# Order of turns, lookups, pair splits and id loads in a DLRM tower kernel on one Trainium2 core

## The chip, the cores and the metric

The kernel runs on one core of one Trainium2 chip. Times are microseconds of device time for one launch. TensorE multiplies matrices into PSUM, VectorE and ScalarE work element by element, GpSimd issues the gathers (indirect DMAs), and SP issues most of the plain DMAs. Each engine runs its own program in order and meets the others at semaphores.

## The reference

26 embedding tables of 128 columns are looked up for 2048 rows of ids. With the dense row that gives 27 vectors per row. All products of two different vectors (351 pairs) are taken, and a three-layer MLP follows:

```python
e = jnp.stack([tbl_0[ids[:, 0]], ..., tbl_25[ids[:, 25]]], axis=1)
combined = jnp.concatenate([r_dense_output[:, None, :], e], axis=1)      # 2048 x 27 x 128
interactions = jnp.einsum('bfd,bgd->bfg', combined, combined)
z = jnp.concatenate([r_dense_output, interactions[:, iu, ju]], axis=1)   # pairs above the diagonal
h = jnp.concatenate([z, r_dense_output], axis=1)                         # 607 columns
h = jnp.maximum(h @ W_top1 + b_top1, 0.0)                                # 512
h = jnp.maximum(h @ W_top2 + b_top2, 0.0)                                # 256
y = h @ W_top3                                                           # 1
```

All inputs are float32. The ids are also given transposed, and the rows of `W_top1` in the order in which the kernel lays out the pairs; both are done ahead of the launch.

## The kernel before

The 2048 rows are 8 chunks of 256, and each chunk is two tiles of 128. A vector reaches the buffer `x` (feature dimension on the partitions, three tile slots) in one of two ways.

*Gathers and turns.* For 17 tables (18 columns with the dense one) GpSimd gathers 128 rows with one indirect DMA per table and tile (L460) into `rows`, two buffers by tile parity. TensorE transposes them in five groups per tile of 4, 4, 4, 4 and 2 (`turn_group`, L474 to L484), and ScalarE or VectorE copies the result to `x`. The gathers of tile t, group q, wait until group q of tile t - 2 has been turned. Tiles 0 and 1 have a sixth group of two.

*Lookups.* Nine small tables (1000 or 1250 rows) lie whole in SBUF, split in a high and a low part. They form five units: (20), (12, 13), (16, 17), (5, 10), (3, 4). SP loads the ids of a unit for the whole chunk to all partitions (`load_ids`, `ids_b`, three buffers). VectorE makes a one-hot of 125 rows for every step (L705, `make_hot`), three steps ahead of TensorE with four buffers, and TensorE multiplies table by one-hot (L497): two products a step for the unit of one table, four for those of two; 8, 8, 8, 8 and 10 steps, 42 a chunk. After a unit's last step ScalarE copies the sums to `x` ("look", `take_lookups`). Chunk 0 takes its tables 3 and 4 by gathers instead and has 32 steps. The last five steps of a chunk (LATE_STEPS) are done in the next chunk's turn.

*Pairs.* Per tile, 64 Gram products (128 instructions) in four banks (L517, `gram_bank`), copied to `cells` half by ScalarE and half by VectorE, then stored to HBM by SP in four DMAs (`store_cells`, L377). When both tiles are stored, 15 DMAs a chunk read the pairs back in the layout of the MLP (`read_pairs`, L332): nine from SP, six from ScalarE ("fetch"). ScalarE rounds them to `x_hi` (`split_input`), VectorE subtracts to get `x_lo` (L732). The dense slice is split the same way (`split_dense`).

*MLP.* Layer one is 48 products (L542), layer two 8 (16 instructions, L548), layer three 2 (4 instructions, L552); ScalarE applies relu and bias, and SP stores y. In the last chunk the split goes slice by slice (`split_slice`).

All engines but GpSimd walk the same list `plan` (L157 to L178) and pick out what is theirs, so the plan is the order of each engine's work. Before the change, chunk c of the middle goes: turns of tile 2c with the five late steps; the first unit of chunk c + 1 around the Gram products of tile 2c, with the fetches of chunk c - 1; the split of chunk c - 1; 8 steps of the second unit; MLP of chunk c - 1 with four steps in it; turns of tile 2c + 1 with most of the 17 remaining steps; Gram products of tile 2c + 1; split of the dense slice. In the last chunk no lookups are left: turns and Gram products of tile 14, MLP 6, then tile 15, then MLP 7. SP also walks the plan: at a "look" it loads the ids for the unit three further on (L475 to L479), waiting first for that unit's one-hots, and at a tile's last Gram bank it stores and reads pairs.

Of the kernel before, what the change touches and what calls it, by code (L numbers as in the profile page):

```python
# [11 lines left out]
P = 128  # L12
# [48 lines left out]
def build(nc, dense, ids, ids_t, tables, W1, b1, W2, b2, W3, scratch, out):  # L61
# [90 lines left out]
    EARLY, MORE = UNIT_STEPS[0], 12  # L152

    def fetches(c):
        return [("fetch", c, k) for k in range(KP)]

    plan = []  # L157
    for c in range(CHUNKS):
        last = c == CHUNKS - 1

        early = [] if last else hot_items(c + 1, 0, EARLY)
        more = [] if last else hot_items(c + 1, EARLY, EARLY + MORE)
        if c == 0:
            plan += spread(turns(0), hot_items(0))
            plan += grams(0) + [("low", 7)] + early + [("low", 8)] + more
# [11 lines left out]
    plan += [("mlp", CHUNKS - 1, 1, m, k) for k in slices for m in range(M1)]  # L177
    plan += mlp(CHUNKS - 1, 2) + mlp(CHUNKS - 1, 3)  # L178
# [14 lines left out]
    with ExitStack() as ctx:  # L193
# [130 lines left out]
        def read_pairs(eng, c, mine):  # L324

            if c:
                eng.wait_ge(x_ready, c)
            for tl in range(TILES):
                eng.wait_ge(stored[tl], 64 * (c + 1))
            of = cells_of(c).rearrange("(k e i) -> e k i", k=BLOCKS, i=FOURS)  # L330
            for k, at, cell, n in mine:
                eng.dma_start(pairs[at:at + n, k, :].rearrange("r (k i) -> r k i", k=BLOCKS),  # L332
                              of[cell:cell + (n - 1) * (F + 1) + 1:F + 1, :, :]).then_inc(
                                  last_up[k] if c == CHUNKS - 1 else pairs_up, 16)

        per_slice = len(lines) // KP
        sp_lines = [line for n, line in enumerate(lines) if n % per_slice < 3]
        act_lines = [line for n, line in enumerate(lines) if n % per_slice >= 3]
# [17 lines left out]
        def _(sp):  # L356
            def load_ids(n):
                c, u = unit_list[n]
                if n >= IDS_BUFS:
                    sp.wait_ge(hot_ready, unit_end(*unit_list[n - IDS_BUFS]))  # L360
                many, step = len(UNITS[u]), UNITS[u][-1] - UNITS[u][0] or 1
                sp.dma_start(ids_b[:, n % IDS_BUFS, 0:many, :],
                             ids_t[UNITS[u][0]:UNITS[u][-1] + 1:step, c * CHUNK:(c + 1) * CHUNK].partition_broadcast(P)).then_inc(
                                 ids_up[n % IDS_BUFS], 16)

# [5 lines left out]
            def store_cells(t):  # L371
                sp.wait_ge(gram_out_a, GBANKS * (t + 1))
                sp.wait_ge(gram_out_v, GBANKS * (t + 1))
                to = cells_of(t // TILES).rearrange("(k f e) -> k f e", k=BLOCKS, f=F)
                for s in range(4):
                    at = s // 2 * HALF + s % 2 * F
                    sp.dma_start(to[t % TILES * 4 + s],  # L377
                                 cells[at:at + F, t % 2, s % 2 * F:(s % 2 + 1) * F, :].rearrange(
                                     "f g i -> f (g i)")).then_inc(stored[t % 2], 16)

# [26 lines left out]
            load_ids(2)  # L407
            for n in range(5, len(hot)):
                load_table(n)
# [159 lines left out]
        def _(act):  # L569
# [15 lines left out]
            def take_lookups(c, u):  # L585
# [15 lines left out]
                last.then_inc(look_out, 1)  # L601

# [54 lines left out]

            for n in range(len(UNITS[0]) + len(UNITS[1])):
                high_part(n)
            for kind, *what in plan:  # L660
# [12 lines left out]
                elif kind == "fetch":  # L673
                    read_pairs(nc.scalar, what[0], [line for line in act_lines if line[0] == what[1]])
                elif kind == "dense_split":
                    split_dense(*what)
                elif kind == "split":
# [9 lines left out]
        def _(dve):  # L687
# [66 lines left out]
            for kind, *what in plan:  # L754
# [14 lines left out]
                elif kind == "split":  # L769
# [36 lines left out]
```

## Time and profile before

| | us |
|---|---|
| median of 3 runs | 431.82 |
| lowest and highest | 426.67 and 434.80 |
| the profiled execution | 429.96 |
| its span, first to last instruction | 428.1 |
| TensorE busy | 346.2 (81%) |
| GpSimd busy | 277.2 (65%) |
| VectorE busy | 218.0 (51%) |
| ScalarE busy | 160.5 (37%) |

The mean granted clock of TensorE is 0.928 of 2.4 GHz. A row of a timeline gives start, duration, engine, line and operation, in square brackets the idle time in front of it and what ended that. A row of the waits says who waited for whom, with the sum in us, the number of waits and the longest. A row of windows gives the length of the stretch, the busy time of each engine with its instructions, and at the end the granted clock, the busy share of the DMA engines and their GB/s. Busy times of TensorE overlap, so the pace is read from starts, not from durations.

### The profile page before, as it was taken

How to read it: one execution, taken by the hardware profiler on the slowest of the kernel's cores; microseconds unless marked ns; L12 is line 12 of the kernel's file. 1: busy time of each engine (PE TensorE's matmuls, PEld its weight loads, DVE VectorE, ACT ScalarE, POOL GpSimd, SP SyncE). 2: the span in 40 equal slices, each digit the busy share in tenths (PEclk: the TensorE clock that was granted, in tenths of full speed). 3: DMA queues.
4: the chain of work that ended last, by engine and by line, in shares of the span. 5: the costliest groups of instructions: out<-in, count | busy, mean ns of one | idle time of the engine just before them, and what ended most of it. 6: DMA issues, size and time to landing. Idle time of an engine off the chain costs nothing.

```text
span 428.1 us, 9812 instructions
## 1 busy us (share of the span) xinstructions
PE 346.2 (81%) x4060; PEld 322.0 (75%) x4060; DVE 218.0 (51%) x446; ACT 160.5 (37%) x282; POOL 277.2 (65%) x284
## 2 busy tenths in 40 slices
PE   0557898759998899949997499966999699949637
PEld 0557897749997889849996499856899599949535
DVE  2567988552575447742575417744177525730210
ACT  2544155312454234412453035421245224532512
POOL 6777777777777777777777756777277775730000
PEclk9999899888999899978999599996999789988969
DMA  6995572573235824563346523465133741240030
GB/s 177 261 227 148 111 214 82 141 158 80 70 107 107 151 57 88 128 138 75 76 109 104 129 63 57 110 136 105 33 89 105 136 101 43 86 102 0 10 62 0
DMA packets 52867, 44.66 MB, mean 104 GB/s; under 512 B 33420, under 2 KB 44948, under 8 KB 52824
## 3 DMA queue, kind: packets, MB, share of 16 engines
q1 hardware_dynamic: 35880, 24.98, 27.8%
q0 software_dynamic: 8832, 18.11, 15.6%
q10 hardware_dynamic: 8112, 0.96, 1.5%
q8 instruction: 32, 0.52, 0.5%
q14 instruction: 11, 0.09, 0.1%
HBM read 38.04 MB, written 5.98 MB: 103 GB/s over the span
## 4 chain that ended last, share of the span: by engine, by line
PE 66%; DMA 12%; POOL 6%; DVE 5%; ACT 4%; issue 4%; ACTq 3%; SPq 0%; DVEq 0%
PE ps_hot L497 28%; PE ps_gram L517 11%; PE ps_mlp L542 11%; DMA pairs<-gram_scratch 8%; PE ps_mlp L548 7%; PE ps_turn L483 6%; POOL rows L460 6%; ACTq L332 3%; DMA rows<-in_tbl,idx 3%; PE ps_mlp L552 2%; ACT x_hi L571 2%; ACT x L571 2%; DVE x_lo L732 2%; DVE onehot L705 2%; DVE tab_lo L691 1%
## 5 line engine op out<-in xcount | busy, mean ns | idle before, releaser
L460 POOL DMA_INDIRECT rows<-in_tbl,idx x276 | 276.3, 1001 | 100.9 <-issue 80.5
L497 PE MATMUL ps_hot<-onehot,tab_hi 125*128 125x256 f32 x588 | 170.1, 319 | 37.5 <-DVE onehot L705 37.4
L705 DVE TENSOR_SCALAR onehot<-ids_b,row_no 125x512 fp32r<-125x512 int32 (+1 forms) x326 | 144.3, 477 | 95.4 <-PE ps_hot L497 93.5
L497 PE MATMUL ps_hot<-onehot,tab_lo 125*128 125x256 f32 x588 | 158.3, 299 | 0.0
L497 PEld LDWEIGHTS ps_hot<-onehot,tab_hi 125*128 125x128 f32 x588 | 121.6, 207 | 43.2 <-DVE onehot L705 38.9
L497 PEld LDWEIGHTS ps_hot<-onehot,tab_lo 125*128 125x128 f32 x588 | 122.3, 208 | 0.2
L517 PE MATMUL ps_gram<-x 128*54 128x54 f32 x2048 | 59.5, 215 | 7.4 <-ACT x L571 3.1
L483 PE MATMUL ps_turn<-ident,rows 128*128 128x128 f32 x292 | 47.2, 280 | 21.8 <-DMA rows<-in_tbl,idx 21.0
L517 PEld LDWEIGHTS ps_gram<-x 128*54 128x54 f32 x2048 | 55.3, 131 | 12.2 <-issue 3.8
L343 DVE COPY cells<-ps_gram 54x432 f32<-54x432 f32 x64 | 39.1, 611 | 48.4 <-PE ps_gram L517 43.6
L571 ACT ACTIVATE x<-ps_turn 128x512 f32<-128x512 f32 (+1 forms) x68 | 45.1, 666 | 39.2 <-PE ps_turn L483 39.0
L571 ACT ACTIVATE x<-ps_hot 128x256 f32<-128x256 f32 (+2 forms) x54 | 33.4, 670 | 61.0 <-PE ps_hot L497 58.0
L483 PEld LDWEIGHTS ps_turn<-ident,rows 128*128 128x128 f32 x292 | 33.1, 142 | 27.2 <-issue 18.3
L571 ACT ACTIVATE cells<-ps_gram 54x432 f32<-54x432 f32 x64 | 33.5, 523 | 48.6 <-PE ps_gram L517 41.9
L542 PE MATMUL ps_mlp<-x_hi,w_hi 117*128 117x256 f32 (+1 forms) x120 | 36.4, 303 | 12.9 <-DVE x_lo L726 8.6
L542 PE MATMUL ps_mlp<-x_lo,w_hi 117*128 117x256 f32 (+1 forms) x120 | 35.8, 298 | 0.0
L542 PE MATMUL ps_mlp<-x_hi,w_lo 117*128 117x256 f32 (+1 forms) x120 | 35.5, 296 | 0.0
L542 PEld LDWEIGHTS ps_mlp<-x_hi,w_hi 117*128 117x128 f32 (+1 forms) x120 | 25.4, 212 | 13.2 <-issue 8.7
L548 PE MATMUL ps_mlp<-hidden,w 128*128 128x256 f32 x128 | 29.0, 380 | 0.2 <-ACT hidden L648 0.2
L648 ACT ACTIVATE hidden<-ps_mlp,bias 128x256 f32<-128x256 f32 x30 | 14.1, 474 | 34.5 <-PE ps_mlp L542 34.5
L548 PEld LDWEIGHTS ps_mlp<-hidden,w 128*128 128x128 f32 x128 | 23.7, 190 | 3.4 <-ACT hidden L648 0.4
L542 PEld LDWEIGHTS ps_mlp<-x_lo,w_hi 117*128 117x128 f32 (+1 forms) x120 | 25.1, 209 | 0.0
(40 smaller groups left out, 128.1 us busy)
## 6 DMA issues: line engine op xcount, KB each, us to landing
ids_b<-in_ids_t SPq DMA_DIRECT2D x31, 256.0 KB, 6.2
gram_scratch<-cells SPq DMA_DIRECT2D x64, 91.1 KB
rows<-in_tbl,idx POOLq DMA_INDIRECT x276, 7.0
pairs<-gram_scratch SPq DMA_DIRECT2D x72, 26.0 KB
x<-in_tbl SPq DMA_DIRECT2D x3, 448.0 KB
ids_b<-in_ids_t SPq DMA_DIRECT2D x8, 128.0 KB, 4.0
rows<-in_r_dense_output SPq DMA_DIRECT2D x16, 64.0 KB
w<-in_tbl SPq DMA_DIRECT2D x2, 448.0 KB
```

The costliest lines, as they stand in the source:

```text
L332: eng.dma_start(pairs[at:at + n, k, :].rearrange("r (k i) -> r k i", k=BLOCKS), of[cell:cell + (n - 1) * (F + 1) + 1:F + 1, :, :]).then_in ...
L343: return copy(cells[mine, t % 2, :, at:at + GB], ps_gram[(GBANKS * t + kb) % 2][mine, 0:GB * TWO].rearrange("p (i c) -> p c i", i=GB))
L460: pool.indirect_dma_start(rows[:, t % 2, row_slot[f], :], None, tables[f - 1], bass.IndirectOffsetOnAxis(ap=idx[:, t, f - 1:f], axis=0)).t ...
L483: last = nc.tensor.transpose(ps_turn[n % 2][:, j, :], rows[:, t % 2, row_slot[f], :], ident[:])
L497: last = nc.tensor.matmul(ps_hot[unit % 2][:, j, :], tab[0:VP, s, :], onehot[0:VP, n % OH_BUFS, j, :], start=(s == 0 and part == 0 and j = ...
L517: last = nc.tensor.matmul(ps_gram[n % 2][half * HALF:half * HALF + TWO, i * TWO:(i + 1) * TWO], two, two, start=True, stop=True)
L542: last = nc.tensor.matmul(ps, w[0:r, k, m * P:(m + 1) * P], of[0:r, k, :], start=k == KD and part == 0, stop=k == KP - 1 and part == 2)
L548: last = nc.tensor.matmul(ps, w2[:, k, m * P:(m + 1) * P], h1[:, k, :], start=k == 0, stop=k == M1 - 1)
L552: last = nc.tensor.matmul(ps[0:1, :], w3[:, k:k + 1], h2[:, k, :], start=k == 0, stop=k == M2 - 1)
L571: return nc.scalar.activation(to, of, ACT.Copy)
L648: last = nc.scalar.activation(h1[:, m, :], ps, ACT.Relu, bias=bias1[:, m:m + 1])
L705: nc.vector.tensor_scalar(onehot[0:VP, n % OH_BUFS, 0:many, :], ids_b[0:VP, unit % IDS_BUFS, 0:many, :], row_no[UNIT_STEPS[u]][0:VP, s:s + ...
```

## The change

What moves in the plan, for a chunk c of the middle (1 to 6):

- The fetches on ScalarE are gone; SP issues all 15 reads of pairs after the last Gram bank of the second tile.
- After the Gram products of tile 2c come 9 more steps (`behind`), then the turns of tile 2c + 1 with four steps, then three steps, ScalarE's half of the split of chunk c - 1, two steps, VectorE's half, two steps, then the MLP with four steps in it, then the last five steps and the Gram products of tile 2c + 1.
- The last chunk: both tiles' turns and Gram products, then split and MLP of chunk 6, then the last split and MLP 7.
- Chunk 0: six steps come before the first turn; the split of W1 comes after the turns of tile 1.
- ScalarE issues the loads of ids: three at its start, then after each copy of a lookup.
- SP's first loads are in another order, and in chunk 0 VectorE makes the low part of the next unit's tables at step 4 of a unit and no longer at step 0 of its own.

The diff, cut to its core:

```diff
+    BEHIND, WITH_TURNS, AHEAD_OF_MLP, IN_MLP = 10, 4, 8, 4
     plan = []
-    for c in range(CHUNKS):
...
-            plan += spread(turns(2 * c)[:-1], hot_items(c, -LATE_STEPS)) + turns(2 * c)[-1:]
-            plan += early[:4] + spread(grams(2 * c), fetches(c - 1)) + early[4:]
-            plan += [("split", c - 1)] + more[:9]
-            plan += mlp(c - 1, 1) + more[9:11] + mlp(c - 1, 2) + more[11:] + mlp(c - 1, 3)
-
-        fill = [] if last else hot_items(c + 1, EARLY + MORE, -LATE_STEPS)
-        plan += spread(turns(2 * c + 1), fill[:-4]) + fill[-4:]
-        plan += spread(grams(2 * c + 1), [] if c else [("w1", k) for k in slices])
-        plan += [] if last else [("dense_split", c)]
-    plan += fetches(CHUNKS - 1) + [("last_split", k) for k in slices]
...
+    for c in range(CHUNKS - 1):
+        late, ahead = hot_items(c, -LATE_STEPS) if c else [], hot_items(c + 1, 0, -LATE_STEPS)
+        early, ahead = ahead[:EARLY + 1], ahead[EARLY + 1:]
+        if c == 0:
+            first = hot_items(0)
+            plan += first[:6] + spread(turns(0), first[6:])
+            plan += grams(0) + [("low", 7)] + early + [("low", 8)]
+        else:
+            plan += spread(turns(2 * c)[:-1], late) + turns(2 * c)[-1:] + early[:4] + grams(2 * c) + early[4:]
+        behind, ahead = ahead[:BEHIND], ahead[BEHIND:]
+        with_turns, ahead = ahead[:WITH_TURNS], ahead[WITH_TURNS:]
+        before_mlp, ahead = ahead[:AHEAD_OF_MLP], ahead[AHEAD_OF_MLP:]
+        in_mlp, ahead = ahead[:IN_MLP], ahead[IN_MLP:]
+        plan += behind + spread(turns(2 * c + 1), with_turns)
+        if c:
+            plan += before_mlp[:4] + [("split_high", c - 1)] + before_mlp[4:6] + [("split_low", c - 1)] + before_mlp[6:]
+            plan += mlp(c - 1, 1) + in_mlp[:2] + mlp(c - 1, 2) + in_mlp[2:] + mlp(c - 1, 3)
+        else:
+            plan += [("w1", k) for k in slices] + before_mlp + in_mlp
+        plan += ahead + grams(2 * c + 1) + [("dense_split", c)]
+    c = CHUNKS - 1
+    plan += spread(turns(2 * c)[:-1], hot_items(c, -LATE_STEPS)) + turns(2 * c)[-1:] + grams(2 * c)
+    plan += turns(2 * c + 1) + grams(2 * c + 1)
+    plan += [("split_high", c - 1), ("split_low", c - 1)] + mlp(c - 1, 1) + mlp(c - 1, 2) + mlp(c - 1, 3)
+    plan += [("last_split", k) for k in slices]
...
@@ sync: first loads, and the walk of the plan
             load_table(0)
-            load_ids(0)
+            load_dense(0)
             load_table(1)
             load_table(2)
-            load_ids(1)
-            load_dense(0)
...
-            load_ids(2)
-            for n in range(5, len(hot)):
+            for n in (5, 7, 6, 8):
                 load_table(n)
...
-                if kind == "look":
-                    n = units_to(*what) + IDS_BUFS
-                    if n < len(unit_list):
-                        load_ids(n)
...
-                        read_pairs(nc.sync, what[0] // TILES, sp_lines)
+                        read_pairs(what[0] // TILES)
@@ scalar
                 last.then_inc(look_out, 1)
+                if unit + IDS_BUFS < len(unit_list):
+                    load_ids(nc.scalar, unit + IDS_BUFS)
...
+            for n in range(IDS_BUFS):
+                load_ids(nc.scalar, n)
...
-                elif kind == "fetch":
-                    read_pairs(nc.scalar, what[0], [line for line in act_lines if line[0] == what[1]])
@@ vector, make_hot
+                if c == 0 and (n == 0 or s == 4 and u + 1 < len(units_of(0))):
+                    for t in UNITS[u + 1 if n else 0]:
+                        low_part(hot.index(t))
                 if s == 0:
-                    if c == 0:
-                        for t in UNITS[u]:
-                            low_part(hot.index(t))
```

## Rows read from the trace of the kernel before

**Rows 1.** The page, part 1: busy us of each engine.

```profile
PE 346.2 (81%) x4060; PEld 322.0 (75%) x4060; DVE 218.0 (51%) x446; ACT 160.5 (37%) x282; POOL 277.2 (65%) x284
```

**Rows 2.** Waits: us in total, times, longest us.

```profile
POOL rows L460 <- issue: 80.5, 264, 0.3
...
PE ps_hot L497 <- DVE onehot L705: 37.4, 16, 7.4
...
DVE x_lo L732 <- ACT x_hi L571: 33.0, 7, 7.0
...
ACT x_hi L571 <- DMA pairs<-gram_scratch: 24.9, 9, 5.6
...
POOL rows L460 <- PE ps_turn L483: 19.3, 11, 7.8
```

**Rows 3.** Timeline of TensorE, the whole span.

```profile
29.07 0.65 PE L483 MATMUL ps_turn<-ident,rows 128*128 128x128 f32 x4 [3.05 <-DMA rows<-in_tbl,idx]
...
78.88 0.69 PE L483 MATMUL ps_turn<-ident,rows 128*128 128x128 f32 x2 [0.59 <-DMA rows<-in_tbl,idx]
...
93.73 0.58 PE L497 MATMUL ps_hot<-onehot,tab_hi 125*128 125x256 f32 x1 [5.13 <-DVE onehot L705]
...
140.67 0.58 PE L497 MATMUL ps_hot<-onehot,tab_hi 125*128 125x256 f32 x1 [2.83 <-DVE onehot L705]
...
293.08 0.58 PE L497 MATMUL ps_hot<-onehot,tab_hi 125*128 125x256 f32 x1 [7.26 <-DVE onehot L705]
...
384.91 0.58 PE L542 MATMUL ps_mlp<-x_hi,w_hi 117*128 117x256 f32 x1 [4.31 <-DVE x_lo L732]
```

**Rows 4.** Windows: one chunk, and the stretch behind its stall.

```profile
268.50:320.00 51.50, 43.16 (x519) 40.39 (x520) 26.14 (x56) 18.25 (x31) 33.60 (x35) 0.93 0.42 94
293.10:297.60 4.50, 4.50 (x22) 4.50 (x23) 3.10 (x7) 0.00 (x0) 3.51 (x4) 0.54 0.21 60
```

**Rows 5.** The chain of work that ended last, in order of time.

```profile
297.58 5.75 PE ps_mlp L542 x48
...
304.29 3.46 PE ps_mlp L548 x16
...
317.03 2.88 PE ps_hot L497 x24
319.91 1.74 PE ps_gram L517 x64
```

**Rows 6.** Timeline of GpSimd: the 55th gather, the longest wait, the last gather.

```profile
76.37 1.02 POOL L460 DMA_INDIRECT rows<-in_tbl,idx  x1 [0.30 <-issue]
...
310.51 0.94 POOL L460 DMA_INDIRECT rows<-in_tbl,idx  x1 [7.84 <-PE ps_turn L483]
...
377.90 0.94 POOL L460 DMA_INDIRECT rows<-in_tbl,idx  x1 [0.30 <-issue]
```

**Rows 7.** Instructions of the tile pairs: min/median/max ns.

```profile
L332 ACTq DMA_DIRECT2D pairs<-gram_scratch x48: 305/420/1607, 83.6 to 411.4; - x48
L571 ACT ACTIVATE x_hi<-pairs x10: 400/842/843, 91.4 to 414.4; 117x768 fp32r<-117x768 f32 x7, 117x256 fp32r<-117x256 f32 x3
L732 DVE TENSOR_TENSOR x_lo<-pairs,x_hi x7: 957/959/959, 92.3 to 383.9; 117x768 fp32r<-117x768 f32 x7
```

**Rows 8.** Instructions of the tile ids_b: min/median/max ns, and landing.

```profile
L362 SPq DMA_DIRECT2D ids_b<-in_ids_t x39: 352/400/2499, 2.2 to 341.5; - x39
...
DMA to landing us min/median/max: 3.4/5.5/8.8
```

**Rows 9.** Timelines of SP, ScalarE and TensorE at the end.

```profile
405.61 1.37 SPq L377 DMA_DIRECT2D gram_scratch<-cells  x4
409.16 3.85 SPq L332 DMA_DIRECT2D pairs<-gram_scratch  x9
...
414.39 0.42 ACT L571 ACTIVATE x_hi<-pairs 117x256 fp32r<-117x256 f32 x1 [0.59 <-DMA pairs<-gram_scratch]
...
413.44 0.55 PE L542 MATMUL ps_mlp<-x_hi,w_hi 128*128 128x256 f32 x1 [8.56 <-DVE x_lo L726]
```

More of the change, by code:

```diff
@@ L151, in build @@
     MLP_GROUPS = M1 + M2 + 1
-    EARLY, MORE = UNIT_STEPS[0], 12
-    def fetches(c):
-        return [("fetch", c, k) for k in range(KP)]
+    EARLY = UNIT_STEPS[0]
+    BEHIND, WITH_TURNS, AHEAD_OF_MLP, IN_MLP = 10, 4, 8, 4
     plan = []
-    for c in range(CHUNKS):
-        last = c == CHUNKS - 1
-        early = [] if last else hot_items(c + 1, 0, EARLY)
-        more = [] if last else hot_items(c + 1, EARLY, EARLY + MORE)
+    for c in range(CHUNKS - 1):
+        late, ahead = hot_items(c, -LATE_STEPS) if c else [], hot_items(c + 1, 0, -LATE_STEPS)
+        early, ahead = ahead[:EARLY + 1], ahead[EARLY + 1:]
@@ L163, in build @@
         if c == 0:
-            plan += spread(turns(0), hot_items(0))
-            plan += grams(0) + [("low", 7)] + early + [("low", 8)] + more
-        else:
-            plan += spread(turns(2 * c)[:-1], hot_items(c, -LATE_STEPS)) + turns(2 * c)[-1:]
-            plan += early[:4] + spread(grams(2 * c), fetches(c - 1)) + early[4:]
-            plan += [("split", c - 1)] + more[:9]
-            plan += mlp(c - 1, 1) + more[9:11] + mlp(c - 1, 2) + more[11:] + mlp(c - 1, 3)
-        fill = [] if last else hot_items(c + 1, EARLY + MORE, -LATE_STEPS)
@@ L173, in build @@
-        plan += spread(turns(2 * c + 1), fill[:-4]) + fill[-4:]
-        plan += spread(grams(2 * c + 1), [] if c else [("w1", k) for k in slices])
-        plan += [] if last else [("dense_split", c)]
-    plan += fetches(CHUNKS - 1) + [("last_split", k) for k in slices]
-    plan += [("mlp", CHUNKS - 1, 1, m, k) for k in slices for m in range(M1)]
-    plan += mlp(CHUNKS - 1, 2) + mlp(CHUNKS - 1, 3)
+            first = hot_items(0)
+            plan += first[:6] + spread(turns(0), first[6:])
@@ L180, in slice_rows @@
+    plan += turns(2 * c + 1) + grams(2 * c + 1)
+    plan += [("split_high", c - 1), ("split_low", c - 1)] + mlp(c - 1, 1) + mlp(c - 1, 2) + mlp(c - 1, 3)
+    plan += [("last_split", k) for k in slices]
+    plan += [("mlp", c, 1, m, k) for k in slices for m in range(M1)] + mlp(c, 2) + mlp(c, 3)
     def slice_rows(k):
@@ L322, in mlp_bank, with load_ids @@
             return ps_mlp[(MLP_GROUPS * c + group_index(layer, m)) % 2][:, 0:CHUNK]
[L324 to L334, printed above, removed]
+        def load_ids(eng, n):
+            c, u = unit_list[n]
+            if n >= IDS_BUFS:
+                eng.wait_ge(hot_ready, unit_end(*unit_list[n - IDS_BUFS]))
+            many, step = len(UNITS[u]), UNITS[u][-1] - UNITS[u][0] or 1
+            eng.dma_start(ids_b[:, n % IDS_BUFS, 0:many, :],
+                          ids_t[UNITS[u][0]:UNITS[u][-1] + 1:step, c * CHUNK:(c + 1) * CHUNK].partition_broadcast(P)).then_inc(
+                              ids_up[n % IDS_BUFS], 16)
         per_slice = len(lines) // KP
-        sp_lines = [line for n, line in enumerate(lines) if n % per_slice < 3]
-        act_lines = [line for n, line in enumerate(lines) if n % per_slice >= 3]
         def gram_copy(copy, t, kb, half):
@@ L356, in _ @@
         def _(sp):
[L357 to L364, printed above, removed]
             def load_dense(t):
@@ L379, in store_cells, with read_pairs @@
                                      "f g i -> f (g i)")).then_inc(stored[t % 2], 16)
+            def read_pairs(c):
+                if c:
+                    sp.wait_ge(x_ready, c)
+                for tl in range(TILES):
+                    sp.wait_ge(stored[tl], 64 * (c + 1))
+                of = cells_of(c).rearrange("(k e i) -> e k i", k=BLOCKS, i=FOURS)
+                for k, at, cell, n in lines:
+                    sp.dma_start(pairs[at:at + n, k, :].rearrange("r (k i) -> r k i", k=BLOCKS),
+                                 of[cell:cell + (n - 1) * (F + 1) + 1:F + 1, :, :]).then_inc(
+                                     last_up[k] if c == CHUNKS - 1 else pairs_up, 16)
             def store_y(c):
@@ L672, in _ @@
                     split_w1(*what)
-                elif kind == "fetch":
-                    read_pairs(nc.scalar, what[0], [line for line in act_lines if line[0] == what[1]])
                 elif kind == "dense_split":
                     split_dense(*what)
-                elif kind == "split":
+                elif kind == "split_high":
                     split_input(*what)
@@ L768, in _ @@
                     split_dense(*what)
-                elif kind == "split":
+                elif kind == "split_low":
                     split_input(*what)
```

## The prediction

> **What bounds the kernel now.** I read the page first. [rows 1] says that TensorE works 346.2 us and GpSimd 277.2 us of the 428.1 us span. TensorE alone looks like the bound, but GpSimd's figure is an undercount: the view of waits [rows 2] gives its gathers another 80.5 us of "issue", that is, time between one gather and the next in which it waits for nothing the profile shows. So 276 gathers cost 276.3 + 80.5 = 357 us, and GpSimd stood still for TensorE in only 19.3 us. Two engines are near their limit, and the question is which one sets the pace once the other is made faster.
>
> Next the waits of TensorE in [rows 2]: 37.4 us for a one-hot of VectorE. Beside it stand 33.0 us of VectorE waiting for `x_hi` in seven places and 24.9 us of ScalarE waiting for `pairs`. That is one chain: VectorE is parked at the split of the pairs, which are still coming from HBM, and the one-hots behind it in program order are not made. TensorE's timeline [rows 3] shows four of the stalls, 2.83 us before 140.67 and 7.26 us before 293.08 among them. There are seven, one a chunk, from 5.13 us before 93.73 to 4.31 us before 384.91 (that one inside an MLP); with 6.07, 7.40 and 3.52 us for the others they add to 36.5 us.
>
> Each stall costs a second time. In the windows [rows 4] the granted clock is 0.54 in the 4.5 us after the stall, so nearly all of it at 1.2 GHz and not 2.4 GHz; 20 products there take 4.5 us, and at the pace of [rows 5] (24 in 2.88 us) they would take 2.4. That is 2.1 us each.
>
> Last, GpSimd's timeline [rows 6]. The 55th gather, the last of tile 2, starts at 76.37 and the 276th at 377.90: 221 steps in 301.5 us. Eleven of the waits are for TensorE, 19.3 us in all, of which 0.3 each is the usual pause; 301.5 - 16.0 = 285.5, or 1.292 us a gather. Nearly all of the 16 us lies in the three long waits (5.58, 7.84 and 3.46 us), in chunks 5 to 7; before them the gathers ran unhindered. A chunk has 34 gathers, so GpSimd needs 43.9 us for one. The TensorE work of one chunk is 43.16 us in the window 268.5 to 320 [rows 4], less the 2.1 us of the slow clock: 41.1 us, of a window of 51.5. So with its stalls TensorE is the slower of the two, and without them GpSimd is, by 2.8 us a chunk. That cap decides the size of the gain.
>
> **The change part by part.**
>
> *The split goes later.* From the end of a chunk's last Gram products to its split there were the turns, 5 + 8 lookup steps and the next Gram products. Now nine more steps with two tables (0.48 us each by [rows 5]), the second tile's turns with four steps, and three steps (ScalarE's half) or five (VectorE's) stand in front: 16 x 0.48 + 5 groups of turns at some 0.35 = 9.5 us more, or 10.4. SP now issues all 15 reads, 6 more at 3.85 / 9 = 0.43 us [rows 9], 2.6 us later at most. Behind them on SP stand the dense load for a tile two further on and the next tile's store, which nobody needs before the next reads; SP's waits for lookups, which stood between them, are gone. The longest stall of 7.4 plus 2.6 is 10.0 us, against 9.5 to 10.4 us of cover. I take all seven stalls as gone, with up to 1 us left as a bound. What is late next are not the pairs but the gathers.
>
> *Second tile's turns in front of the MLP.* The same 18 transposes and five copies; nothing is added. They free the row buffers earlier, so the three long waits of GpSimd (the 7.84 us one in [rows 6] ends just where the MLP ends and the turns begin) go. Nothing holds GpSimd then: tile t needs tile t-2 turned, 44 us before. The last gather starts at 76.37 + 221 x 1.292 = 361.9 instead of 377.90, a gain of 16.0 us. The stalls and slow clock taken from TensorE (36.5 + 7 x 2.1 = 51 us) can't be had beyond this; the rest turns into TensorE waiting for gathers at the turns.
>
> *Loads of ids on ScalarE.* 39 issues of 0.40 us median, 2.5 us at most [rows 8], move behind the copy of the lookups; 48 issues of pair reads (0.42 us each) leave ScalarE for SP [rows 7]. That is even. Landing takes 5.5 us median, 8.8 at most [rows 8]. The tightest use leaves some 8 us (eight two-table steps, one more, the turns and four steps) from a lookup's last product to the first one-hot of the unit three further, and 1.4 us more since one-hots run three steps ahead. Copy 0.9, issue 0.4 and landing 5.5 make 6.8. No row shows an instruction that waits for `ids_b`, so nothing is gained there either: zero, with the bound below as a rival.
>
> *Start.* Six lookup steps stand in front of the first turn, low parts come four steps earlier, table loads are reordered. Everything up to tile 2 runs at the pace of the gathers: the turn at 78.88 waited for them [rows 3], 2.5 us after the last one began. I take zero; without that cover the six steps are worth 2.5 us.
>
> *The end.* Before, from the last gather (377.90) to the end it took 50.2 us: MLP 6 first, then tile 15, the pairs and MLP 7 in a row. After, MLP 6 runs while the pairs of chunk 7 travel. From the last gather: landing 2.5; transposes and copy 1.0; Gram products 3.7 at full clock and up to 5.2 after a wait, say 4.5; last copy 0.6; both halves of the split of chunk 6, 0.84 + 0.96 [rows 7]; MLP 6 layer one 5.75 [rows 5] to 7.6 (it was 7.6 after the stall of 4.31), say 6.7; layers two and three 3.46 + 0.95, with relu 0.5; copy of y 0.6; dense halves 1.4; MLP 7 from first product to end, 428.1 - 413.44 = 14.7 with a slow start, 13.2 without [rows 9], say 14. Sum 38.0 us. The other branch: Gram results ready for the store 8.6 us after the last gather (2.5 + 1.0 + 4.5 + 0.6), reads from 3.55 us later [rows 9], 15 x 0.43 = 6.4, last slice split 1.4 after the last issue (414.39 against 409.16 + 3.85): 20.0, against 24.0 for the first branch up to MLP 7. Hidden by 4 us.
>
> *Sum.* 361.9 + 38.0 = 399.9. TensorE is so near to GpSimd that some of its waits will count: I allow 0.7 us a chunk for six chunks, 4 us (bounds 0 and 15, below). 404 us of span. The profiled execution took 429.96 us for a span of 428.1, so 1.9 is added: 406 us. The median of the runs is 431.82 (426.67 to 434.80), 1.9 above the profiled one; I predict without that.
>
> **A rule against it.** After the change TensorE waits for gathers with little to fill: the margin of 2.8 us a chunk comes as one or two waits at the last groups of the second tile's turns. The waits of [rows 3] speak both ways: after 2.83 us the next products took 0.58 us, at 1.2 GHz, after 3.05 us (before 29.07) they ran at full speed. One such fall costs 2.1 us a chunk, 41.1 + 2.1 = 43.2, still under 43.9: nothing on the end. Two cost 4.2. The Trainium skill, "TensorE: Matmul & The Clock Gate", in "HAM oscillation", tells of a kernel whose every loop turn began with the array cold because it waited for data each time. By that rule the fall would come in each chunk, as in B below, and the trace agrees for six of six stalls of 2.83 us or more ahead of lookups after the first tile.
>
> **The rivals.** *A, the forecast:* gathers set the pace from tile 2 to the end, 400 to 412 us, chance 0.60.
>
> *B, the slow clock keeps TensorE the bound:* two falls a chunk and 1 us of small waits, 41.1 + 4.2 + 1.0 = 46.3 against 43.9; 2.4 x 6 = 14 us on top of 406, 412 to 423 us. For it: the thin margin of 2.8 us. Against it: where TensorE is late it waits less, and the fall goes. 0.20.
>
> *C, no change: a new wait for ids.* ScalarE's issue comes after the copy, so a load that lands late stops VectorE and then TensorE, in two units of each chunk. 2.8 us a chunk are hidden by the margin; for 427 us (21 more over 6.5 chunks) each of the two must be 3.0 us late, a landing of some 11 us. [rows 8] has 8.8 as its longest. This also stands for a late split of like size. 423 to 440 us, 0.14.
>
> *D, slower: turns wait with nothing behind them.* TensorE stands at the turns in program order, and all lookups, the MLP and the Gram products behind it then run at 1.2 GHz. A chunk must take (440.5 - 406) / 6.3 = 5.5 us more, 49.4 us: 8.3 us beyond TensorE's 41.1, or 79 products at 0.105 us extra each, four stalls' worth in every chunk. No window of the trace has more than one. Over 440 us, 0.06.
>
> **How the numbers follow.** The likeliest case gives 406 us, 400 to 412 by its own. With B the range reaches to 423; below 399 the gathers at 1.292 us and the 38 us of the end would both have to shrink. That leaves out C, D and a little of A: 399 to 423 us. About 2% is what a measurement can tell here: faster by over 2% (under 423.2) is A and B, 0.80; the same is C, 0.14; slower is D, 0.06.
>
> **What would show it.** Right: GpSimd's last gather starts near 362 with no wait for TensorE above a microsecond; the waits of TensorE for one-hots fall from 37 us to under 8, and its waits for gathers rise to 20 us or more; the last gather stands 38 to 42 us before the end, and MLP 6 lies between the last Gram products and MLP 7. Wrong: one-hots that wait for `ids_b` (C), a granted clock near 0.5 for more than a tenth of each chunk (B, D), ScalarE still waiting at the split while TensorE stands in front of the MLP, or gathers slower than 1.35 us.

## The result and the profile after

The changed kernel took 412.36 us (410.70 to 413.51, four runs) against 430.23 of the kernel before (426.67 to 434.80) beside it: a ratio of 0.9608, 95% interval [0.9525, 0.9691]. Ratios are taken over the quicker runs of either kernel, so they need not be the quotient of the medians. Its profiled execution took 412.26 us for a span of 410.4. The kernel before scatters by 4.5% between runs (417.65 to 436.73 beside the run with all ids on SP, below), the changed one by under 1%; medians of different comparisons are therefore set side by side only to about 1%. Even the quickest of all runs of the kernel before lies above the slowest of the changed one (414.32, in the first comparison below).

Engine totals of the changed kernel answer to [rows 1]: TensorE hardly changed (346.2 to 347.7), GpSimd is 5.5 us busier with the same 276 gathers.

```profile
PE 347.7 (85%) x4060; PEld 323.5 (79%) x4060; DVE 217.0 (53%) x446; ACT 158.3 (39%) x282; POOL 282.7 (69%) x284
```

The view of waits of the changed kernel (us in total, times, longest), against [rows 2]; lines of the code moved up by one or so:

```profile
POOL rows L459 <- issue: 81.4, 267, 0.3
...
PE ps_hot L496 <- DVE onehot L706: 24.5, 7, 11.6
...
PE ps_turn L482 <- DMA rows<-in_tbl,idx: 13.3, 6, 3.3
...
PE ps_gram L516 <- issue: 9.4, 4, 3.8
...
DVE x_lo L733 <- ACT x_hi L570: 3.7, 7, 0.7
PE ps_mlp L541 <- DVE x_lo L733: 3.6, 7, 1.8
POOL rows L459 <- DMA idx<-in_ids: 3.0, 1, 3.0
...
POOL rows L459 <- PE ps_turn L482: 2.4, 8, 0.3
```

The chain that made the stalls is gone: VectorE's 33.0 us behind `x_hi` are 3.7, the 24.9 us of ScalarE behind `pairs` appear in no row, and GpSimd's 19.3 us behind TensorE are 2.4 in pauses of 0.3. What is left of 24.5 us behind one-hots is mostly the start (11.59 and 7.79 us). One row has grown, `ps_gram <- issue`, from 1.3 us in three stops before to 9.4: four stops of TensorE in the middle of Gram products, for which the profile names no releaser.

GpSimd's timeline of the changed kernel: first, 55th and last gather, against [rows 6].

```profile
4.61 1.10 POOL L459 DMA_INDIRECT rows<-in_tbl,idx  x1 [2.96 <-DMA idx<-in_ids]
...
80.11 0.94 POOL L459 DMA_INDIRECT rows<-in_tbl,idx  x1 [0.30 <-issue]
...
369.27 0.95 POOL L459 DMA_INDIRECT rows<-in_tbl,idx  x1 [0.30 <-issue]
```

The last gather starts 8.6 us earlier than before (377.90) and stands 41.1 us before the end, not 50.2. Both parts are the gain: 8.6 + 9.1 = 17.7 us of span. From the 55th on, (369.27 - 80.11) / 221 = 1.308 us a gather.

TensorE's timeline of the changed kernel, the stops of the middle and the steps of the end:

```profile
103.82 0.65 PE L482 MATMUL ps_turn<-ident,rows 128*128 128x128 f32 x4 [3.33 <-DMA rows<-in_tbl,idx]
...
184.11 1.55 PE L516 MATMUL ps_gram<-x 128*54 128x54 f32 x27 [2.02 <-issue]
...
230.38 2.20 PE L516 MATMUL ps_gram<-x 128*54 128x54 f32 x41 [3.85 <-issue]
...
372.61 0.69 PE L482 MATMUL ps_turn<-ident,rows 128*128 128x128 f32 x2 [2.21 <-DMA rows<-in_tbl,idx]
374.00 5.54 PE L516 MATMUL ps_gram<-x 128*54 128x54 f32 x128 [0.70 <-ACT x L570]
...
381.89 0.47 PE L541 MATMUL ps_mlp<-x_hi,w_hi 117*128 117x256 f32 x1 [1.79 <-DVE x_lo L733]
...
395.67 0.53 PE L541 MATMUL ps_mlp<-x_hi,w_hi 128*128 128x256 f32 x1 [2.02 <-DVE x_lo L727]
```

Windows of the changed kernel (columns as in [rows 4]): the one chunk without any stop, the one with the longest, the stretch behind that longest stop, and the end after the last gathers:

```profile
272.25:314.08 41.83, 41.14 (x513) 38.40 (x512) 25.65 (x56) 18.13 (x31) 32.38 (x32) 1.00 0.48 109
223.90:272.20 48.30, 43.12 (x512) 40.49 (x512) 26.19 (x56) 18.07 (x31) 37.02 (x38) 0.93 0.43 102
230.40:235.00 4.60, 4.60 (x52) 4.50 (x53) 2.95 (x7) 1.42 (x3) 3.44 (x4) 0.50 0.52 124
368.00:410.40 42.40, 31.95 (x270) 27.29 (x270) 5.08 (x10) 12.09 (x26) 1.89 (x2) 0.80 0.13 32
```

From the Gram products of one even tile to those of the next, the six chunks of the middle take 48.1, 45.4, 45.0, 48.4, 41.8 and 46.9 us (45.9 on the average) where [rows 4] had 51.5. The granted clock is 1.00, that is 2.4 GHz, only through the fifth. Over the fourth it is 0.93 and over the other four 0.96, as each has a stretch at 1.2 GHz behind a stop or a wait: it is 0.50 in the 4.6 us behind the stop of 3.85 us. In the end, where TensorE waits again and again, it is 0.80.

### The profile page after: what moved, and what is told of

It is laid out like the page before. It is cut to its first block, busy times and chain, and to the rows that moved or that the text cites. A ratio compares the mean times of both kernels' runs of the same rounds, so it can differ in the third digit from the quotient of the medians.

```text
span 410.4 us, 9788 instructions
## 1 busy us (share of the span) xinstructions
PE 347.7 (85%) x4060; PEld 323.5 (79%) x4060; DVE 217.0 (53%) x446; ACT 158.3 (39%) x282; POOL 282.7 (69%) x284
## 4 chain that ended last, share of the span: by engine, by line
PE 56%; POOL 24%; issue 10%; DMA 4%; ACT 3%; DVE 2%; POOLq 0%; ACTq 0%; DVEq 0%
POOL rows L459 24%; PE ps_hot L496 22%; PE ps_gram L516 11%; PE ps_mlp L541 10%; PE ps_mlp L547 6%; PE ps_turn L482 5%; DMA rows<-in_tbl,idx 3%; PE ps_mlp L551 2%; DVE x_lo L733 1%; ACT x_hi L570 1%; DMA idx<-in_ids 1%; PE ps_turn L541 1%; ACT x L570 1%; POOLq L201 0%; ACT y L570 0%
## 5 line engine op out<-in xcount | busy, mean ns | idle before, releaser
L459 POOL DMA_INDIRECT rows<-in_tbl,idx x276 | 281.8, 1021 | 86.8 <-issue 81.4
L496 PE MATMUL ps_hot<-onehot,tab_hi 125*128 125x256 f32 x588 | 167.9, 316 | 24.5 <-DVE onehot L706 24.5
L496 PE MATMUL ps_hot<-onehot,tab_lo 125*128 125x256 f32 x588 | 156.7, 297 | 0.0
L516 PE MATMUL ps_gram<-x 128*54 128x54 f32 x2048 | 62.5, 221 | 13.8 <-issue 9.4
L516 PEld LDWEIGHTS ps_gram<-x 128*54 128x54 f32 x2048 | 58.4, 137 | 18.6 <-issue 11.3
L482 PE MATMUL ps_turn<-ident,rows 128*128 128x128 f32 x292 | 47.5, 286 | 16.3 <-DMA rows<-in_tbl,idx 13.3
L570 ACT ACTIVATE x<-ps_turn 128x512 f32<-128x512 f32 (+1 forms) x68 | 43.9, 664 | 28.7 <-PE ps_turn L482 27.9
L482 PEld LDWEIGHTS ps_turn<-ident,rows 128*128 128x128 f32 x292 | 33.9, 145 | 19.9 <-DMA rows<-in_tbl,idx 15.6
L541 PEld LDWEIGHTS ps_mlp<-x_hi,w_hi 117*128 117x128 f32 (+1 forms) x120 | 24.1, 201 | 7.7 <-DVE x_lo L733 5.1
L541 PEld LDWEIGHTS ps_mlp<-x_lo,w_hi 117*128 117x128 f32 (+1 forms) x120 | 24.2, 202 | 0.0
```

Source lines behind the costliest of these rows:

```text
L459: pool.indirect_dma_start(rows[:, t % 2, row_slot[f], :], None, tables[f - 1], bass.IndirectOffsetOnAxis(ap=idx[:, t, f - 1:f], axis=0)).t ...
L482: last = nc.tensor.transpose(ps_turn[n % 2][:, j, :], rows[:, t % 2, row_slot[f], :], ident[:])
L496: last = nc.tensor.matmul(ps_hot[unit % 2][:, j, :], tab[0:VP, s, :], onehot[0:VP, n % OH_BUFS, j, :], start=(s == 0 and part == 0 and j = ...
L516: last = nc.tensor.matmul(ps_gram[n % 2][half * HALF:half * HALF + TWO, i * TWO:(i + 1) * TWO], two, two, start=True, stop=True)
L541: last = nc.tensor.matmul(ps, w[0:r, k, m * P:(m + 1) * P], of[0:r, k, :], start=k == KD and part == 0, stop=k == KP - 1 and part == 2)
L570: return nc.scalar.activation(to, of, ACT.Copy)
```

## The experiments

The theory: behind the change the gathers set the pace, because the late split took the stalls from TensorE and the earlier turns took GpSimd's waits. Rivals: TensorE still sets it (then more gathers cost nothing), or only one of the two moves counts, or the moves of queues do.

**Which engine sets the pace.** Twelve gathers more, one per tile from tile 4 on, into rows that nobody reads; the results stay as they are. Once in the changed kernel, once in the kernel before; beside them the changed kernel again.

```diff
-for f in group_features(group):
+for f in group_features(group) + ([5] if q == 4 and t >= 4 else []):
```

> The changed kernel as it is, as the partner of the runs beside it. Both theories: 412 us (ratio 0.96), the last gather near 369 us and some 41 us from it to the end.

> The changed kernel with one more gather per tile from tile 4 on (table 4's rows into a slot that nobody reads there): 12 more gathers, nothing else. If the gathers set the pace, the last one moves by 12 x 1.308 = 15.7 us to 385 and the time goes to about 428 us. If TensorE sets it (it did not wait for a gather between 104 and 327 us), less than half of that shows: under 420 us.

> The kernel before with the same 12 more gathers. If TensorE with its stalls paced the kernel before, the 15.7 us go into the 16.0 us that GpSimd waited for it: the time stays within 4 us of before (430 us), and GpSimd's waits for TensorE fall from 19.3 to under 6 us. If the gathers paced it, 446 us.

Measured: the changed kernel 412.94 us (411.85 to 414.32), with the gathers 424.28 (423.09 to 427.39); the kernel before 430.70 (421.18 to 436.67), with them 428.92 (419.41 to 433.03). The waits of the changed kernel with twelve more:

```profile
PE ps_turn L482 <- DMA rows<-in_tbl,idx: 29.5, 15, 5.0
...
POOL rows L459 <- PE ps_turn L482: 2.1, 7, 0.3
```

and those of the kernel before with twelve more:

```profile
POOL rows L460 <- PE ps_turn L483: 2.1, 7, 0.3
```

So 11.3 us are 0.95 us of time for each gather, with TensorE waiting longer for rows (18.1 us in the unedited rerun, 29.5 now) and GpSimd for TensorE only in pauses of 0.3. It is less than the 15.7 us expected: the last gather moved by 11.9 us (371.81 to 383.72), as a gather took 1.304 us on the average of this execution and 1.318 in the rerun's, and its start was 0.5 us earlier. In the kernel before the twelve cost nothing that shows, and took the 19.3 us of [rows 2] away: GpSimd's waits became work. The pace went from TensorE to the gathers.

**The late split alone undone.** The split stands where it stood, right behind the first Gram products and their lookups; all else as changed.

```diff
 plan += ... + early[:4] + grams(2 * c) + early[4:]
+plan += [("split_high", c - 1), ("split_low", c - 1)]
...
-plan += before_mlp[:4] + [("split_high", c - 1)] + before_mlp[4:6] + [("split_low", c - 1)] + before_mlp[6:]
+plan += before_mlp
```

> The changed kernel with both halves of the split put back in front of the nine steps and the second tile's turns. If the late place of the split is what took the stalls away, VectorE again stands at the split for 5 to 8 us in each of six chunks with the slow clock behind it, a chunk takes some 51 us and the time is 435 to 450 us. If the turns ahead of the MLP did it, the time stays under 418 us.

Measured 420.86 us (419.56 to 422.69): 8 us lost against the changed kernel beside it, much less than expected. TensorE's timeline of this kernel shows three of its stalls and the Gram products of the last but one tile:

```profile
194.12 0.39 PE L497 MATMUL ps_hot<-onehot,tab_hi 125*128 125x256 f32 x1 [2.23 <-DVE onehot L707]
...
292.74 0.58 PE L497 MATMUL ps_hot<-onehot,tab_hi 125*128 125x256 f32 x1 [7.46 <-DVE onehot L707]
...
342.36 0.58 PE L497 MATMUL ps_hot<-onehot,tab_hi 125*128 125x256 f32 x1 [6.86 <-DVE onehot L707]
...
378.84 3.69 PE L517 MATMUL ps_gram<-x 128*54 128x54 f32 x128 [1.11 <-ACT x L571]
```

The stalls come back, some 20 us in all. Yet GpSimd never waits more than 0.3 us, and its last gather starts at 369.31, as in the changed kernel. With the early turns the row buffers come free in time, and TensorE takes up most of its lateness where it would have waited for rows. What shows in the time is only the lateness it still has at the end: these Gram products start at 378.84, in the changed kernel at 360.93.

**The turns alone undone.** The second tile's turns go behind the MLP again, except in the first chunk; the late split stays.

```diff
-plan += behind + spread(turns(2 * c + 1), with_turns)
+plan += behind + with_turns + ([] if c else turns(1))
...
-plan += ahead + grams(2 * c + 1) + [("dense_split", c)]
+plan += (spread(turns(2 * c + 1), ahead) if c else ahead) + grams(2 * c + 1) + [("dense_split", c)]
```

> The changed kernel with the second tile's turns put back behind the MLP in chunks 1 to 6 (the steps that ran with them stay in front). If the turns' place freed the row buffers and so took away GpSimd's three long waits, those return and the time is over 418 us. If GpSimd waited before only because TensorE was late from its stalls, it has 22 us of lead to spend, its waits stay at 0.3 us and the time stays within 3 us of the changed kernel (413 us).

Measured 408.94 us (408.41 to 410.92), ratio 0.9612 [0.9501, 0.9722]. Waits of this kernel:

```profile
POOL rows L459 <- PE ps_turn L482: 3.7, 12, 0.3
```

GpSimd does not wait here either; the last gather starts at 368.28. With the stalls gone, turns behind the MLP are early enough. So in these two runs either move alone keeps GpSimd from waiting, and the place of the turns is worth nothing that shows as long as the split is late. Both undone together was not tried; what lies between the early split (420.86) and the kernel before (430.70, its quickest run beside it 421.18) is therefore not divided among the other moves.

**The end's new order undone.** MLP 6 goes in front of tile 15 again.

```diff
-plan += turns(2 * c + 1) + grams(2 * c + 1)
 plan += [("split_high", c - 1), ("split_low", c - 1)] + mlp(c - 1, 1) + mlp(c - 1, 2) + mlp(c - 1, 3)
+plan += turns(2 * c + 1) + grams(2 * c + 1)
```

> The changed kernel with the order of before in the last chunk: MLP 6 between the Gram products of tile 14 and the turns of tile 15. TensorE has the Gram products of tile 14 behind it only at 365 us, so MLP 6 ends near 378, after the last gather's rows are there (372.6): Gram results of tile 15 some 6 us later, the last MLP 2 us later, 415 us. If instead TensorE had time to spare before the last gather, MLP 6 is hidden there and the time falls by 5 us to 408.

Measured 413.53 us (409.71 to 418.94), ratio 0.9674 [0.9541, 0.9807]: no difference from the changed kernel that these runs can tell. The profiled execution is the slowest of the four, so it says little of the median: behind its later gathers (the last at 372.12) the pairs are late (a stop of 4.86 us inside MLP 7), in place of MLP 6 behind the last tile.

**The start.** The first three loads of ids go back to SP's queue, in the order of before; the later ones stay on ScalarE.

```diff
 load_table(0)
+load_ids(sp, 0)
...
+load_ids(sp, 1)
...
-for n in range(IDS_BUFS):
-    load_ids(nc.scalar, n)
```

> The changed kernel with the first three loads of ids back on SP, behind the tables' first loads in the old order; all later ones stay on ScalarE. If those 640 KB ahead of the first table and beside the first ids of the gathers made the start late (first gather at 4.6 us against 2.7, the 55th at 80.1 against 76.4), the 55th comes near 76.4 and the time falls by 3 to 4 us to 409 us. If the start is hidden, it stays at 413 us.

Measured 408.09 us (405.98 to 409.60), ratio 0.9560 [0.9438, 0.9682]. GpSimd's timeline of this kernel, first and 55th gather:

```profile
2.88 1.10 POOL L462 DMA_INDIRECT rows<-in_tbl,idx  x1 [1.23 <-DMA idx<-in_ids]
...
77.87 1.02 POOL L462 DMA_INDIRECT rows<-in_tbl,idx  x1 [0.30 <-issue]
```

The wait for `idx` falls from 2.96 to 1.23 us and the 55th gather comes 2.2 us earlier. Over all runs of the changed order the 55th gather starts at 79.5 to 81.5 us in seven profiled executions with the first ids on ScalarE, and at 76.0 to 78.4 in five with them on SP, so the start is worth some 3 us; the medians, 408.1 against 412.4, part by 4 across two comparisons. ScalarE issued its three loads at 0.75 us, at the same moment as SP the small load of `idx`, which then landed 3.6 us after its issue; with the first ids further back in SP's queue it took 1.9. The edit moves the loads of ids both to another queue and to a later moment; which of the two counts is not shown. The Trainium skill, "DMA: Bandwidth & Descriptors", in "Issuing engines are not separate DMA queues", says that transfers started by different engines run on the same 16 DMA engines and interleave. These two landings agree.

**All ids on SP.** The start as above and the later loads of ids on SP as well, behind its 15 reads of the pairs.

```diff
-if unit + IDS_BUFS < len(unit_list):
-    load_ids(nc.scalar, unit + IDS_BUFS)
...
+if kind == "look":
+    n = units_to(*what) + IDS_BUFS
+    if n < len(unit_list):
+        load_ids(sp, n)
```

> The run with the first ids on SP (408.1 us) and all later loads of ids on SP too; the split stays late. If the late split covers the landing of the pairs, the queue of the ids is worth nothing: 408 us within 3. If the loads on ScalarE gain by themselves, over 412 us. The stops of TensorE inside the Gram products without a named cause (2.0 to 3.9 us in chunks 2 to 4) stay if the reads of the pairs cause them, and go if the loads on ScalarE do.

Measured 426.58 us (422.06 to 431.90), ratio 1.0120 [1.0055, 1.0184]: all of the gain gone, where I had expected next to nothing. Waits of this kernel:

```profile
DVE onehot L709 <- DMA ids_b<-in_ids_t: 34.8, 7, 6.3
...
POOL rows L466 <- PE ps_turn L489: 9.2, 7, 4.0
...
PE ps_gram L523 <- issue: 2.3, 2, 2.0
```

SP's timeline of this kernel in one chunk:

```profile
284.81 8.00 SPq L382 DMA_DIRECT2D pairs<-gram_scratch  x15
292.87 0.36 SPq L363 DMA_DIRECT2D rows<-in_r_dense_output  x1
293.27 0.44 SPq L337 DMA_DIRECT2D ids_b<-in_ids_t  x1
```

The reads hold SP's queue for 8.0 us, the load of ids stands behind them, and VectorE's one-hots wait 5.11 us for it (until 298.98) and TensorE 4.37 us for them. Six such stalls of 4.4 to 5.6 us, one a chunk, sum to 29.5 us, and GpSimd waits for TensorE again, 3.69 and 3.96 us. So the early turns keep GpSimd from waiting only while TensorE is not too late: some 20 us of stalls they covered, these they did not.

**Both queue moves undone.** As the last, and six of the 15 reads of each chunk but the last issued by ScalarE again, between Gram products as before. Same comparison as the last.

```diff
-for k, at, cell, n in lines:
+for k, at, cell, n in [line for n, line in enumerate(lines) if n % per_slice < 3 or c == CHUNKS - 1]:
...
+plan += ... + early[:4] + spread(grams(2 * c), fetches(c - 1)) + early[4:]
```

> As the run beside it, and six of the 15 reads of pairs back on ScalarE between the Gram products (the last chunk's stay on SP): all queues of before, the order of the changed kernel. If only the order counts, 408 us within 3. If ScalarE's issues hold up its copies of the Gram banks on the way that ends last, over 412 us. The unnamed stops in the Gram products fall under 1 us if SP's 15 reads in a row cause them.

Measured 407.12 us (405.95 to 409.66), ratio 0.9593 [0.9505, 0.9681]. Waits of this kernel:

```profile
DVE onehot L727 <- DMA ids_b<-in_ids_t: 15.6, 6, 3.9
```

The one-hots still wait for ids, 15.6 us in six waits, 3.9 the longest, but the margin covers it. So the two moves of queues go together: 15 reads on SP cost 19 us when the ids stay there, nothing that shows when these go to ScalarE; and both together bring nothing over the queues of before that these medians can tell (408.1 with them, 407.1 without, both with the start of before). What that run keeps of the change is the order of the work, and it holds the whole gain.

**The early split with the later ids on SP.** The edits of the early split and of the later ids together, the first three loads on ScalarE: is it ScalarE's issue of ids that brings the pairs late?

```diff
+plan += [("split_high", c - 1), ("split_low", c - 1)]
...
-if unit + IDS_BUFS < len(unit_list):
-    load_ids(nc.scalar, unit + IDS_BUFS)
...
+if kind == "look":
+    n = units_to(*what) + IDS_BUFS
```

> The run with the early split (420.9 us, stalls of 2.8, 0.8, 2.2, 7.5 and 6.9 us), and also the loads of ids inside the plan back on SP, so that a 256 KB load follows right behind the reads of the pairs. If those loads on SP's queue made the pairs land late in the kernel before, the stalls return to some 6 us in each chunk and the time goes to 426 to 432 us. If not, it stays at 421 us.

Measured 418.93 us (411.94 to 422.43), and not the 426 to 432 expected. The stalls are even, 3.35 to 4.00 us, six of them, 22.5 us in all, against some 20 with ids on ScalarE. The sum of the stalls does not hang on the queue of the ids, as far as one execution of each can tell; this side theory fell. With the ids on SP the early split is 8 us quicker than the late one (426.58), although its start is the slower of the two. VectorE waits 20.7 us at the split and 7.6 for ids here, 3.5 and 34.8 there: as long as the ids stand behind 15 reads on SP, the late split moves the wait from the pairs to the ids.

**A better end.** With the start of before, MLP 6's split and layer one are put among the last tile's turns, where TensorE waits for the last gathers.

```diff
-plan += turns(2 * c + 1) + grams(2 * c + 1)
-plan += [("split_high", c - 1), ("split_low", c - 1)] + mlp(c - 1, 1) + mlp(c - 1, 2) + mlp(c - 1, 3)
+plan += turns(2 * c + 1)[:3] + [("split_high", c - 1), ("split_low", c - 1)] + mlp(c - 1, 1)
+plan += turns(2 * c + 1)[3:] + grams(2 * c + 1) + mlp(c - 1, 2) + mlp(c - 1, 3)
```

> The first three loads of ids on SP as in the run beside it, and layer one of MLP 6 between the third and the fourth group of turns of tile 15, where TensorE waits for gathers for 4.8 us. If the end is set by TensorE's chain behind the last gather, the last MLP begins 3 us earlier (the reads of the pairs are then what it waits for) and with the start the time is 406 us. If the reads set the end already, only the start shows: 409 us.

Measured 402.69 us (401.29 to 403.74), ratio 0.9439 [0.9333, 0.9544], under every run of the kernel with the start of before alone (408.09, from 405.98, in the same comparison). TensorE's timeline of this kernel:

```profile
367.59 0.58 PE L544 MATMUL ps_mlp<-x_hi,w_hi 117*128 117x256 f32 x1 [3.23 <-DVE x_lo L734]
...
376.35 3.69 PE L519 MATMUL ps_gram<-x 128*54 128x54 f32 x128 [1.01 <-ACT x L573]
...
386.86 0.35 PE L544 MATMUL ps_mlp<-x_hi,w_hi 128*128 128x256 f32 x1 [2.01 <-DVE x_lo L728]
```

In the kernel with the start of before alone MLP 7 starts at 393.05, 24.5 us after the last gather (368.51); here at 386.86, 22.1 us after it (364.81). The Gram products of the last tile take 3.69 us at a granted clock of 1.00, in place of 4.99 us at 0.70, with layer one ahead of them instead of a wait. From the last gather (364.81) to the end are 37.1 us, against 39.3 (407.8 - 368.51) with the start of before alone: the edit's own share is 2.2 us, where 3 were expected of it. The other 3.7 us of the two spans lie in earlier gathers, and there ahead of the edit (the 220th starts at 290.39 against 295.95); why, no run here settles.

Last, that with the turns behind the MLP and the dense slice of the last split in front of MLP 6's layer two:

```diff
-plan += turns(2 * c + 1)[3:] + grams(2 * c + 1) + mlp(c - 1, 2) + mlp(c - 1, 3)
-plan += [("last_split", k) for k in slices]
+plan += turns(2 * c + 1)[3:] + grams(2 * c + 1) + [("last_split", KD)] + mlp(c - 1, 2) + mlp(c - 1, 3)
+plan += [("last_split", k) for k in range(KP)]
```

> Together: first ids on SP, second tile's turns behind the MLP, layer one of MLP 6 between the third and fourth group of turns of tile 15, and the dense slice of chunk 7 split ahead of layers two and three of MLP 6. If gathers set the pace the last one starts near 364 us, and the end follows in some 35 us: 401 us, 2 us under the run with layer one in the wait (402.7). If TensorE without the wait at the turns was worth 4 us of its own, 399 us or less.

Measured 402.22 us (400.94 to 405.20), ratio 0.9510 [0.9384, 0.9636]: no difference from the last that can be told. In its profiled execution the end is 33.3 us long (399.1 - 365.84), and ScalarE's timeline shows what limits it now:

```profile
384.83 0.42 ACT L573 ACTIVATE x_hi<-pairs 117x256 fp32r<-117x256 f32 x1 [2.18 <-DMA pairs<-gram_scratch]
...
386.98 0.42 ACT L573 ACTIVATE x_hi<-pairs 117x256 fp32r<-117x256 f32 x1 [1.74 <-DMA pairs<-gram_scratch]
...
389.20 0.42 ACT L573 ACTIVATE x_hi<-pairs 117x256 fp32r<-117x256 f32 x1 [1.80 <-DMA pairs<-gram_scratch]
```

The pairs' way through HBM, the second branch of the prediction's end, has come to the front. These two versions beat the kernel before, and by their medians the changed one (412.4) by some 10 us.

## Why the prediction was right, and where its steps missed

The forecast was 406 us, with 400 to 412 for case A; measured 412.36, inside the range and 0.4 us past the end of A, in the band given to B. The mechanism is still A's: the gathers set the pace, as the twelve more show. Of the span, 404 = 361.9 + 38.0 + 4 became 410.4 = 369.27 + 41.1. Three terms were too small, the start by 3.7 us, the pace of the gathers by 3.6 and the end by 3.1; the 4 us allowed for slips were not needed and hid a good third of that, which was luck. The terms, one by one:

- **Stalls of the late split, all seven gone: right.** No one-hot wait above 1.8 us is left after the start, and no row of ScalarE waiting for pairs. That they could not be had whole was right too; how little of them shows was not foreseen before the run with the early split, where undoing the late split cost 8 us and not 22 or more, as most of the 20 us of stalls is taken up by TensorE's margin over the gathers.
- **Gathers pace from tile 2 on: right, and shown** by twelve more of them, which cost 11.3 us here and nothing that shows before. The size was off: 1.308 us for 1.292, or 221 x 0.016 = 3.6 us. GpSimd is 5.5 us busier in all, so the gathers themselves took longer; by what, no run settles. The average of the same kernel's second execution is 1.318.
- **"They free the row buffers earlier, so the three long waits of GpSimd go": this step missed.** The waits went, but with the turns put back they stay away. They were the shadow of TensorE's stalls; in the runs with one of the two moves undone, the other suffices.
- **TensorE's 41.1 us a chunk and a margin of 2.8: right only for a chunk without stops.** That one takes 41.8 us, against 34 x 1.308 = 44.5 of gathers, a margin of 2.7. (The window of [rows 4] holds 22 products, not 20, so the slow clock there cost 1.9 us and not 2.1.) The other five take 45.0 to 48.4 us, more than their gathers: stops in Gram products, which the prediction did not have, waits, and the slow clock behind both. None of it reached the gathers: GpSimd never paused for TensorE above 0.31 us, and in the last chunk, which has no lookups, TensorE caught up and waited for rows again (2.61 and 2.21 us). So the 4 us for slips were not spent.
- **Start, "I take zero": missed.** The first gather waits 2.96 us for `idx` and the 55th comes 3.7 us later than in [rows 6]. The prediction weighed the six lookup steps, and left out what the ScalarE loads do to the small load ahead of the gathers. With the first ids on SP, most of that comes back.
- **The end, 38.0 us: 41.1.** Landing and wait 3.34 for 2.5, transposes and copy 1.39 for 1.0, Gram products 5.54 for 4.5 (the bound was 5.2; the granted clock over them was 0.58), MLP 7 14.73 for 14; the other terms together were within 0.3. That MLP 6 moved behind tile 15 hides the pairs was right in mechanism, yet putting it back costs nothing that shows.
- **Ids, "zero": right for the time, wrong as a part.** The prediction weighed the move to ScalarE by itself and called it even. Its worth is that SP's 15 reads no longer stand in front of the ids: with these left on SP the whole gain is lost. C's wait is real, but on the queue that the change had left.

Rival B came by half, and not in the time. It asked for two falls of the clock a chunk; there was about one, in five of six chunks of the profiled execution, three of them behind the stops in Gram products that the prediction did not have. The granted clock by chunk was 0.93 to 1.00, and GpSimd did not wait for it. The sign named for B and D, half clock for more than a tenth of each chunk, showed in one chunk only (0.93 over 48.3 us makes some 6.8 us). The Trainium skill, "TensorE: Matmul & The Clock Gate", in "HAM oscillation", tells of a loop in which every turn began cold behind its wait. The trace agrees in part: one fall in five of six chunks, without cost to the time, as GpSimd never waited for TensorE. The end, at 0.80, is where the clock shows in the time. D did not come.

Of the signs named ahead, three missed. The last gather started at 369.27 and not near 362. One-hot waits fell to 24.5 us and not under 8, as the start has two long ones (19.4 us together) where TensorE before waited for its first rows. Waits for gathers were 13.3 us (18.1 in the second execution) and not 20; that the stops in Gram products kept TensorE late, so that it had less to wait for, is likely but not shown.

## What to carry to other kernels

When two engines are within a few per cent of each other, removing stalls from one is worth only the distance to the other, and each of several moves may do it alone: undo them one by one before crediting any. An in-order issue queue must be read as a line of customers: moving reads onto it is free only if what stands behind them is moved off. At the end of a kernel, look for work to put into the waits for the last data, and then see which transfer has come to the front.

## What the runs showed of the hardware

TensorE's stops inside Gram products, for which the profile gives only "issue", come at the same places of the program wherever they show (41 products before the end of the tile's products, or 27, 13, 5). In the kernel before, the one with 41 left is 0.60 us long; with the later ids issued by ScalarE just ahead of the reads it is 3.0 to 3.85 us, and these waits sum to 7.9 to 11.1 us in all nine executions of that kind, the changed kernel's among them. With the later ids on SP they sum to 2.3 to 2.9 us, with the 15 reads on SP or nine of them, and to 1.3 us in the kernel before. So their length hangs on the loads of ids from ScalarE, but for the stop with 5 left, which is 1.9 to 2.1 us with the ids on SP and 0.9 to 1.5 where it shows with them on ScalarE. In the changed kernel the stops are 498, 498 and 374 matmuls apart, that is 4, 4 and 3 times some 124.5, so their places are counted in TensorE's instructions and not in time. Through what the loads lengthen them, the profile does not name, and it stays open. Their worth cannot be read off either: the kernels with and without them end at 408.1 and 407.1 us, and the second has waits for ids in their place.

A small load at the start was of use 1.7 us later (2.96 against 1.23 us of GpSimd's wait) when three loads of ids were issued from ScalarE at the same moment; over all runs of the changed order that wait is 2.85 to 3.56 us in seven executions with these loads on ScalarE and 0.99 to 1.23 in five without.
